# A two-layer attention block on eight cores: score products of one size within a pair, narrow reciprocals, row factors by four products

**Trace summary.** The page is one execution under the profiler, slowest core; times in us unless marked ns, Lnnn a source line. Parts: engine busy times, 40 slices in busy tenths (PEclk is TensorE's granted clock), DMA queues, the critical chain, the costliest instruction groups (busy, mean ns, idle before and its releaser), DMA issues.

```text
span 83.4 us, 1642 instructions; the slowest of 8 cores (82.0 to 83.5 us)
## 1 busy us (share of the span) xinstructions
PE 72.9 (87%) x570; PEld 49.7 (60%) x572; DVE 56.3 (68%) x142; ACT 39.0 (47%) x93; POOL 29.7 (36%) x62
## 2 busy tenths in 40 slices
PE   4985699999999999999689399599979899998970
PEld 1363578965676896275457248367534577995730
DVE  1034298999997551789988989955648967828630
ACT  1521046278668944192784921883033353532110
POOL 5960418251557997999300014000000500000220
PEclk9999999999999999999999999999999999999998
DMA  0889999995000211001000000000000000000011
GB/s 10 213 228 261 331 333 259 292 335 151 14 8 0 73 13 14 9 6 17 0 0 0 0 0 8 0 0 0 0 8 0 0 0 0 0 0 0 0 63 63
DMA packets 4502, 5.65 MB, mean 68 GB/s; under 512 B 1842, under 2 KB 2831, under 8 KB 4495
## 3 DMA queue, kind: packets, MB, share of 16 engines
q1 hardware_dynamic: 4207, 5.47, 22.7%
q10 hardware_dynamic: 288, 0.09, 0.7%
HBM read 5.05 MB, written 0.26 MB: 64 GB/s over the span
## 4 chain that ended last, share of the span: by engine, by line
PE 64%; DVE 16%; DMA 9%; issue 5%; ACT 2%; SPq 1%; DVEq 0%; ACTq 0%
DMA xT<-in_xT 9%; PE PS L973 7%; PE PS L1082 5%; PE PS L810 5%; PE PS L960 5%; PE PS L1023 4%; PE PS L865 4%; PE PS L923 4%; PE PS L1000 4%; DVE neg_max L564 3%; PE PS L1054 3%; PE PS L1115 2%; PE PS L846 2%; PE PS L802 2%; PE PS L1102 2%
## 5 line engine op out<-in xcount | busy, mean ns | idle before, releaser
L377 POOL TENSOR_TENSOR rstd<-ve,half_neg 128x2 f32<-128x2 f32 (+1 forms) x12 | 8.0, 664 | 43.2 <-DVE ve L655 35.8
L564 DVE TENSOR_REDUCE neg_max<-PS 128x1 f32<-128x1024 f32 (+1 forms) x8 | 9.4, 1210 | 2.7 <-PE PS L960 2.7
L973 PE MATMUL PS<-ident,probs 128*128 128x128 f32 (+1 forms) x64 | 9.4, 274 | 1.8 <-ACT probs L747 1.0
L747 ACT ACTIVATE probs<-PS,neg_max 128x1024 f32<-128x1024 f32 (+1 forms) x8 | 8.9, 1114 | 4.5 <-DVE neg_max L564 4.5
L973 PEld LDWEIGHTS PS<-ident,probs 128*128 128x128 f32 (+1 forms) x64 | 6.8, 140 | 6.0 <-issue 3.3
L802 PE MATMUL PS<-warm 128*128 128x512 bf16 x25 | 7.8, 447 | 1.2 <-DVE warm L486 1.2
L756 ACT ACTIVATE probsT<-PS 128x512 f32<-128x512 f32 (+1 forms) x8 | 4.5, 567 | 5.2 <-PE PS L973 5.0
L579 DVE COPY probsT<-PS 128x512 f32<-128x512 f32 (+1 forms) x8 | 5.2, 651 | 2.0 <-PE PS L973 2.0
L773 ACT ACTIVATE en<-en,rstd 128x616 f32<-128x616 f32 x4 | 3.2, 808 | 5.0 <-DVE en L618 5.0
L960 PE MATMUL PS<-kT,qT 32*128 32x512 f32 (+1 forms) x40 | 5.5, 626 | 0.0
L802 PEld LDWEIGHTS PS<-warm 128*128 128x128 bf16 x27 | 3.0, 116 | 4.0 <-issue 1.9
(11 more groups left out here) (134 smaller groups left out, 151.8 us busy)
## 6 DMA issues: line engine op xcount, KB each, us to landing
x_sb<-in_x SPq DMA_DIRECT2D x4, 256.0 KB, 6.9
xT<-in_xT SPq DMA_DIRECT2D x4, 256.0 KB, 7.7
w_qkv<-in_w_qkv SPq DMA_DIRECT2D x1, 832.0 KB, 9.2
w_o<-in_w_o SPq DMA_DIRECT2D x1, 512.0 KB, 10.0
w_out<-in_w_out SPq DMA_DIRECT2D x1, 512.0 KB, 10.5
w<-in_w SPq DMA_DIRECT2D x1, 256.0 KB, 4.0
rows<-in_rows SPq DMA_DIRECT2D x1, 256.0 KB, 11.0
out<-res SPq DMA_DIRECT2D x2, 128.0 KB, 1.8
```

The costliest lines, as they stand in the source:

```text
L377: return pool.tensor_tensor(dst, src, half_neg[:, 0:n], ALU.pow)
L564: dve.tensor_reduce(neg_max[0:m, t:t + 1], PS[0:m, s_banks(t), :].rearrange("p b k -> p (b k)"), X_AXIS, ALU.max, negate=True).then_inc(s_ ...
L747: act.activation(probs[0:m, t % 3, :], PS[0:m, s_banks(t), :].rearrange("p b k -> p (b k)"), ACT.Exp, bias=neg_max[0:m, t:t + 1], accum_ou ...
L973: mm = pe.transpose(PS[:, 4 + half, at * P:at * P + m], probs[0:m, t % 3, k * P:(k + 1) * P], ident[0:m, 0:m])
```

**Old kernel.**

| | before |
|---|---|
| time, median of 2 (lowest to highest) | 88.67 us (85.69 to 91.64) |
| the profiled execution, its time | 86.26 us |
| its span on the slowest core | 83.4 us (other cores from 82.0) |
| TensorE busy | 72.9 us (87%) |
| VectorE busy | 56.3 us (68%) |
| ScalarE busy | 39.0 us (47%) |
| GpSimd busy | 29.7 us (36%) |
| chain that ended last: TensorE, VectorE, DMA | 64%, 16%, 9% |
| granted TensorE clock | 0.995 to 1.000 |

**Computes.**

```python
q, k, v = (projections of layernorm(x), per segment of 256 rows)   # (b, h, t, dh)
attn = jnp.einsum('bhqd,bhkd->bhqk', q, k) * scale
attn = jax.nn.softmax(attn, axis=-1)
attn_out = jnp.einsum('bhqk,bhkd->bhqd', attn, v)
...
x = x + _L0_xattn_ref(_layernorm(x), ctx, ...)      # 77 keys
x = x + _L0_ffn_ref(_layernorm(x), ...)             # the self-attention above
x = x + _L1_xattn_ref(ctx, ctx, _layernorm(x), ...) # 16 heads, 77 keys
x = x + _L1_ffn_ref(_layernorm(x), ...)
```

**Patch.** Within a pair, every score product now has as many queries as the pair's shortest part: 64 in pairs 0 and 3, 128 in pairs 1 and 2. Only tile 0 changes by that: two products for each half of the keys rather than one. The reciprocals are no longer written 64 times side by side (128 columns for a pair); there is one column a tile. The turned and repeated reciprocals come from four products a pair, each with one column read 32 times as the weights and the identity as the moving side, rather than from one transpose of 128 columns. In TensorE's order, the row factors of pairs 0 and 3 stand later.

```diff
--- before.py
+++ after.py
@@ -132,9 +132,9 @@
 
 OUT_GROUPS = [(0, 1), (1, 2), (2, 3), (3, 5)]
 TILES_PE = [("s", 0), ("vp", 1, 1), ("vp", 2, 0), ("vp", 2, 1), ("t", 0, 0), ("t", 0, 1), ("s", 1), ("t", 1, 0), ("vp", 3, 0),
-            ("t", 1, 1), ("vp", 3, 1), ("t", 2, 0), ("t", 2, 1), ("s", 2), ("t", 3, 0), ("r", 0), ("t", 3, 1), ("pv", 0), ("op", 0),
+            ("t", 1, 1), ("vp", 3, 1), ("t", 2, 0), ("t", 2, 1), ("s", 2), ("t", 3, 0), ("t", 3, 1), ("r", 0), ("pv", 0), ("op", 0),
             ("t", 4, 0), ("s", 3), ("t", 4, 1), ("r", 1), ("pv", 1), ("t", 5, 0), ("zT", 0), ("t", 5, 1), ("t", 6, 0), ("op", 1, 0),
-            ("t", 6, 1), ("op", 1, 1), ("r", 2), ("pv", 2), ("t", 7, 0), ("r", 3), ("t", 7, 1), ("e", 0, 0), ("op", 1, 2), ("pv", 3),
+            ("t", 6, 1), ("op", 1, 1), ("r", 2), ("pv", 2), ("t", 7, 0), ("t", 7, 1), ("e", 0, 0), ("op", 1, 2), ("r", 3), ("pv", 3),
             ("op", 1, 3)]
 TAIL_PE = [("tt", 0, 0), ("e", 0, 1), ("zT", 1), ("e", 1, 0), ("tp", 0, 0),
            ("tt", 0, 1), ("e", 1, 1), ("wf", 0), ("tt", 1, 0), ("tp", 0, 1), ("tt", 1, 1), ("tp", 1, 0), ("aT", 0), ("tp", 1, 1),
@@ -230,7 +230,7 @@
         values = sb("values", [P, T, D])
         neg_max = sb("neg_max", [P, NT])
         row_sum = sb("row_sum", [P, NT])
-        rec0 = sb("rec0", [P, NP, P])
+        rec0 = sb("rec0", [P, NT])
         probs = sb("probs", [P, 3, S])
         probsT = sb("probsT", [P, 2 * PAIR, T, P])
         rec_rows = sb("rec_rows", [P, NP, P])
@@ -567,8 +567,7 @@
             def pair_rec(p):
                 tiles = slice(PAIR * p, PAIR * (p + 1))
                 dve.wait_ge(p_ready, PAIR * (p + 1))
-                dve.reciprocal(rec0[:, p].rearrange("q (s r) -> q s r", s=PAIR),
-                               row_sum[:, tiles].unsqueeze(2).to_broadcast([P, PAIR, P // PAIR])).then_inc(rec_ready, 1)
+                dve.reciprocal(rec0[:, tiles], row_sum[:, tiles]).then_inc(rec_ready, 1)
 
             def tile_turned(t):
                 m = ROWS_OF[t]
@@ -952,9 +951,11 @@
                     pe.wait_ge(q_turned, 32)
                 else:
                     pe.wait_ge(p_ready, PAIR * p)
-                for t in range(PAIR * p, PAIR * (p + 1)):
+                tiles = range(PAIR * p, PAIR * (p + 1))
+                some = min(n for t in tiles for _, _, _, n in TILES[t])
+                for t in tiles:
                     for turn in range(TURNS):
-                        for h, q0, p0, n in TILES[t]:
+                        for h, q0, p0, n in [(h, q0 + at, p0 + at, some) for h, q0, p0, n in TILES[t] for at in range(0, n, some)]:
                             j, r = head_at(h)
                             rows = slice((r + turn) % HR * DH0, ((r + turn) % HR + 1) * DH0)
                             mm = pe.matmul(PS[p0:p0 + n, s_banks(t), :][:, turn], qT[rows, turn, Q_AT[j] + q0:Q_AT[j] + q0 + n],
@@ -983,7 +984,11 @@
                     pe.wait_ge(x2_ready, 2)
                 if p >= 2:
                     pe.wait_ge(zT_sb, 1)
-                pe.transpose(PS[:, ROW_BANK, 0:P], rec0[:, p, :], ident[:, :]).then_inc(rr_ps, 1)
+                for g in range(HR):
+                    t = PAIR * p + g // PG
+                    mm = pe.matmul(PS[g * DH0:(g + 1) * DH0, ROW_BANK, 0:P], rec0[:, t:t + 1].to_broadcast([P, DH0]), ident[:, :],
+                                   start=True, stop=True)
+                mm.then_inc(rr_ps, 1)
 
             def pair_values(p):
                 if p == 0:
```

**Estimate beforehand.** Bound by whichever engine is last at each handover of score tiles. Gains of 0.9, 0.85 and 0.6 us, together 2.3, less 0.2 for row factors: 2.1 us off 86.26, predicted 84.2 us, range 82.6 to 86.7.

**After the run.** The kernel now needs 3.4% less time.

| | before | after |
|---|---|---|
| time, median (lowest to highest) | 86.85 us, 10 runs (85.16 to 91.64) | 84.81 us, 11 runs (82.29 to 91.24) |
| ratio to the kernel before | | 0.9656, 95% interval 0.9606 to 0.9705 |
| profiled execution, core 4: span | 83.5 us | 80.1 us |
| core 4: first score product starts | 32.80 us | 31.76 us |

The kernel is faster by 3.4%, 2.9 us of 85.6. The ratio compares undisturbed executions; the medians of the table hold the others too, and so stand closer together.

A forecast was written before the change was run, and what follows sets the result against it.

The forecast's parts named there:

- Pair 0's scores: TensorE, pair 0's score products: cut to 64 queries, sixteen records overlap and take about 1.1 us, 1.0 us less.
- the first turning: TensorE, start of the first turning at 37.22 us: moves up by 0.8 us, and so do pair 1's scores.
- The reciprocals: VectorE, each under 0.1 us, not 0.94; first overlaps the scores' gain (together 0.9 us), second adds 0.85, third perhaps 0.6.
- the fourth reciprocal: VectorE, last of the four reciprocals: falls where TensorE is the busy one and brings nothing.
- The row factors and the order: TensorE, eight records cost 0.25 us as before; first comes a turning later, delaying tile 4's exponentials 0.3 us; 0.2 us subtracted.
- The way to slower: TensorE: concurrent score products slow one another, row factors cost drains; gain and 0.5 us more lost, 86.8 us; slower 0.05.

**Why the kernel became faster, and where the prediction missed.**

The cause: the reciprocals of the row sums no longer hold VectorE. Each wrote 128 columns in 0.94 us and now writes two in 0.15 us, and three of the four stood ahead of something that the whole stretch waited for. With only the reciprocals made wide again, the stretch from the first score product to the last output product took 28.08 us, against 26.42 us in the changed kernel and 28.83 us before: 1.66 of the 2.41 us gained there. Cutting the scores of pair 0 to one size gave 0.53 us by itself and 0.40 us on top of the rest. The row factors and TensorE's order together gave 0.22 us.

**Pair 0's scores: right, and by the mechanism.** Pair 0 are the first two of the eight score tiles. The prediction said that products of 128 and of 64 queries do not overlap while products of one size do, and that sixteen records would take 1.1 us instead of 2.1. They took 1.11 us. With pair 1 made of both sizes its scores went from 1.14 to 2.15 us; with every pair at 64 queries each took 1.11 us. The Trainium skill, TensorEngine Tiling (Array Packing), section Tiling Modes, under Key Properties, says: "Changing tiling mode (not just tile) drains the TensorE". The trace agrees, for the width of the weights as well: tile 1's weights of 64 columns were loaded only when tile 0's products of 128 were done, 1.1 us after the first of these.

**What that is worth at the first turning: a little over-rated.** Forecast 0.8 us, measured 0.58 (4.25 to 3.67 us after the first scores). The start was read from the chain, which cuts it where the product before it ends (37.22 us); the timeline has the turning start at 37.05 us.

**The reciprocals: right in kind and order, the sizes in part by luck.** A narrow reciprocal was to take under 0.1 us and took 0.15. Forecast were 0.9 us gained by the maximum of tile 2, 0.85 more by the factor of pair 0, 0.6 more by the maximum of tile 6, and nothing from the fourth reciprocal. Measured 0.82, then 0.68 (1.50 at the first output product, which waits for that factor), then 0.71 (2.21): two steps came out smaller and one larger, and the sum is nearer than its parts. By the products with the values of pair 2 the gain stood at 2.20, and behind the fourth reciprocal VectorE waited 1.07 us for them: nothing from that one. The 0.94 us of each was not what a reciprocal gives back: with pair 0's scores at one size, the first gives 0.30 us (the maximum of tile 2 starts at 5.97 instead of 6.27 us after the first scores), since VectorE then waits 0.41 us for the scores.

**The row factors and the order: the term with the wrong sign.** The prediction took 0.2 us off: the new products were to cost as much as the transpose, and the row factor of pair 0 comes one turning later and delays the exponentials of tile 4. It does delay them: the maximum of tile 4 gained 0.75 us, those exponentials 0.42. But the delay is gone at the first output product, which waits for VectorE: with wide reciprocals and pair 0's scores at one size that product starts 14.54 us after the first scores, whether the row factors and the order are the old ones or the new. The new products are dearer than the transpose by 0.13 us in pairs 0 and 1 (from the turnings to the values' products of pair 1 it is 0.83 us with them and was 0.69); with wide reciprocals the second output product starts at 21.16 us either way, so this too was absorbed there.

What the prediction left out is that the row factor of pair 3 moved from between the last two turnings to behind the energies, the first products of the next part. On core 4, before and then after:

```profile
57.28 0.46 PE L973 MATMUL PS<-ident,probs 64*128 64x64 f32 x4
57.67 0.33 PE L986 MATMUL PS<-ident,rec 128*128 128x128 f32 x1
57.93 0.46 PE L973 MATMUL PS<-ident,probs 64*128 64x64 f32 x4
58.33 0.44 PE L1047 MATMUL PS<-mask_add,ident_b 128*128 128x308 bf16 x2
```

```profile
54.02 0.71 PE L974 MATMUL PS<-ident,probs 64*128 64x64 f32 x8
54.66 0.43 PE L1052 MATMUL PS<-mask_add,ident_b 128*128 128x308 bf16 x2
```

From the start of the turnings to what follows them it was 1.05 us and is 0.64. Of these 0.4 us the row products take back 0.24 us further on (56.38 to 56.62 us). So the energies came 2.62 us earlier, and 2.41 of that reached the end. Measured as a whole, the row factors and the order bring 0.22 us rather than cost 0.2. That is the larger part of why the stretch gained 2.4 and not 2.1 us, and by the trace it is the place of pair 3's row factor that brings it, not the form of the products; no run has the one without the other.

**The rest lies outside the stretch.** Forecast were 2.1 us, and the ratio of 0.9656 gives 2.9. The stretch accounts for 2.4. The time less the slowest core's span was 1.8 to 2.9 us in 20 executions of the kernel before and 1.9 to 2.1 us in four executions of a kernel with only the scores of pair 0 changed, but 1.7 to 1.9 us in every execution of the changed kernel and of the five others that make the row factors by products. The medians are 2.3 to 2.5 us for the kernel before and 1.7 us after, so 0.6 us or a little more of the time outside the spans is gone. The prediction had no term for this, and what it is, no run shows: those kernels share the row products and the new order. It is left open.

**The way to slower did not happen.** Eight products at once did not slow one another (1.11 us for sixteen records, 1.10 for twelve), and the row products of 32 columns took 0.24 us in each pair, 0.13 us more than the transpose in two of the four; this was not enough to eat the gain. With two row products of 64 columns instead it took 0.37 us in each pair, and the end came 0.49 us later.

**What to carry to other kernels.**

Do not write repeated values with an engine that others wait for: compute one column, and repeat it where it is read, here as the weights of a small product on TensorE. Among small products on TensorE keep one shape in a group that should overlap, even if that takes more products; sixteen records of one size took half as long as twelve of two sizes. An idle engine is not a spare one: look for who stands behind its work in the other engines' orders before pricing a longer stretch by its idle time. With pair 1's scores of two sizes TensorE had 1.0 us more to do ahead of an idle time of 0.66 us, and the end came 0.77 us later.

**What the runs showed of the hardware.**

- Score products on 32 rows with weights of 64 and of 128 columns do not overlap: 2.15 us for twelve records of both widths, 1.10 to 1.14 us for eight, twelve or sixteen of one, each record by itself 0.6 us.
- A VectorE reciprocal of 128x128 took 0.94 us, of 128x2 0.15 us: columns that only repeated a value were paid for too.
- Row products of 64 columns ahead of products of 32 columns held these up for 0.37 us, four of 32 columns for 0.24 us. From the last record of one group to the first of the next it was 0.20 us in pair 1 where the width of the weights changed (128 to 64 or 32 columns, 64 to 32), and 0.09 to 0.11 us where it did not.
- The time outside the slowest core's span differed between the kernels: medians of 2.3 to 2.5 us before and 1.7 us after. The reason is open.
